# A gated delta-rule layer and its FP4 feed-forward: the first half's outputs inside the recurrence

**Trace summary.** How to read it: one execution, slowest core, us unless ns; L and a number is a source line. 1 busy time by engine, 2 the same in 40 slices (tenths; PEclk the granted TensorE clock), 3 DMA queues, 4 the chain that set the end, 5 groups by cost and what they waited for, 6 DMA issues and landing times.

```text
span 64.6 us, 2201 instructions; the slowest of 8 cores (62.7 to 64.6 us)
## 1 busy us (share of the span) xinstructions
PE 50.1 (78%) x907; PEld 36.0 (56%) x907; DVE 43.0 (67%) x174; ACT 29.3 (45%) x78; POOL 25.6 (40%) x36
## 2 busy tenths in 40 slices
PE   0993869999909998883748995896987979996850
PEld 0520368788709966663416994694611456883640
DVE  4556663994887999990273214799779926999730
ACT  5300401689994313711832803899178445060500
POOL 5030450000276997948949999400400080000000
PEclk9999965557985599999955558999999999999999
DMA  0959870000000000000000000000000000000011
GB/s 0 212 52 290 245 266 27 5 0 0 0 10 0 0 10 0 0 10 0 10 0 15 0 0 10 0 0 0 0 0 0 0 0 10 5 0 0 0 41 41
DMA packets 1306, 2.03 MB, mean 31 GB/s; under 512 B 144, under 2 KB 1168, under 8 KB 1296
## 3 DMA queue, kind: packets, MB, share of 16 engines
q1 hardware_dynamic: 1296, 1.89, 11.7%
HBM read 1.76 MB, written 0.13 MB: 29 GB/s over the span
## 4 chain that ended last, share of the span: by engine, by line
DVE 40%; PE 30%; DMA 7%; ACT 6%; issue 6%; POOL 6%; SPq 1%; DVEq 0%; POOLq 0%; ACTq 0%
DMA first_sb<-first 7%; DVE x L1077 4%; PE bank L722 3%; POOL w_xs L407 3%; PE bank L574 3%; PE bank L829 3%; PE bank L739 3%; PE bank L611 3%; PE bank L614 3%; DVE hh L1187 2%; ACT w_abs L503 2%; PE bank L607 2%; DVE h_xs L1127 2%; DVE w_amax L1006 2%; PE bank L604 1%
## 5 line engine op out<-in xcount | busy, mean ns | idle before, releaser
L585 PE MATMUL bank<-idle_wide 128*128 128x512 f32 (+2 forms) x18 | 9.7, 663 | 3.7 <-DVE idle L854 1.7
L585 PEld LDWEIGHTS bank<-idle_wide 128*128 128x128 f32 x18 | 3.4, 219 | 9.3 <-DVE h L878 2.7
L359 POOL TENSOR_TENSOR r<-var,minus_half 128x2 f32<-128x2 f32 x2 | 1.5, 738 | 10.0 <-DVE var L1177 5.1
L359 POOL TENSOR_TENSOR sc_klen<-sc_n2k,plus_half 128x8 f32<-128x8 f32 x1 | 1.6, 1636 | 8.3 <-DVE sc_n2k L957 8.3
L580 PE MATMUL bank<-idle 128*128 128x256 bf16 x36 | 4.1, 272 | 0.0
L1054 DVE TENSOR_TENSOR state<-grow,bank 128x64 f32<-128x64 f32 x6 | 1.3, 222 | 4.1 <-PE bank L722 4.1
L580 PEld LDWEIGHTS bank<-idle 128*128 128x128 bf16 x36 | 3.5, 98 | 0.7 <-issue 0.2
L574 PE MATMUL bank<-nl,n_low 32*32 32x64 f32 x64 | 2.0, 308 | 1.6 <-DVE n_low L976 1.6
L416 POOL TENSOR_TENSOR w_big<-w_max,w_xs 128x1152 f32<-128x1152 f32 x1 | 2.6, 2617 | 0.9 <-DVE w_max L1048 0.9
L574 PEld LDWEIGHTS bank<-nl,n_low 32*32 32x32 f32 x64 | 1.7, 163 | 1.9 <-ACT taps_v L474 1.9
L574 PE MATMUL bank<-rhs,u_inv 32*32 32x96 f32 x64 | 1.8, 244 | 1.3 <-issue 1.1
(11 more groups left out here) (248 smaller groups left out, 150.3 us busy)
## 6 DMA issues: line engine op xcount, KB each, us to landing
late_sb<-late SPq DMA_DIRECT2D x1, 768.0 KB, 7.3
gate_sb<-gate SPq DMA_DIRECT2D x1, 224.0 KB, 5.9
ln_rows_sb<-ln_rows SPq DMA_DIRECT2D x1, 192.0 KB, 4.3
first_sb<-first SPq DMA_DIRECT2D x1, 151.0 KB, 4.7
const_sb<-const SPq DMA_DIRECT2D x1, 130.0 KB, 4.6
x_sb<-x SPq DMA_DIRECT2D x1, 128.0 KB, 2.4
value_sb<-value SPq DMA_DIRECT2D x1, 128.0 KB, 5.4
out<-out_sb SPq DMA_DIRECT2D x2, 64.0 KB, 1.6
```

What stands on the lines that cost most here:

```text
L359: return pool.tensor_tensor(out, base, exponent, ALU.pow)
L585: mm(bank[:, b, 512 - size:], idle_wide[:, 0:P], idle_wide[:, 0:size], start=True, stop=True)
```

**Old kernel.**

| what | value |
|---|---|
| median of 2 runs | 66.6 us (66.36 to 66.84) |
| the profiled execution: its own time, its span | 66.41 us, 64.6 us |
| spans of the eight cores | 62.7 to 64.6 us |
| granted TensorE clock, mean of a core | 0.864 to 0.887 |

**Reference program.**

```python
xn = layernorm(x_in)
h = rmsnorm(layernorm(xn) * g + b, rms_in_w)
q, k, v = (silu(causal_conv(h @ W)) for W in (Wq, Wk, Wv))   # 4 heads, keys 32 wide, values 64 wide
q = l2norm(q) * 32 ** -0.5; k = l2norm(k)
g = -exp(A_log) * softplus(h @ Wa + dt_bias); beta = sigmoid(h @ Wb)
for t in range(256):                                # state S: 32 x 64 for each head
    S = S * exp(g[t])
    S = S + outer(k[t], (v[t] - k[t] @ S) * beta[t])
    o[t] = q[t] @ S
o = rmsnorm(o, o_norm_w) * silu(h @ Wg)
x1 = xn + o @ Wo
x2 = x_in + x1 + gelu(layernorm(x1) @ W2 + b2)
y = layernorm(x2)                            # then, with FP4 rounding of each operand in blocks of 16:
out = x2 + fp4(silu(fp4(y) @ w_gate.T) * (fp4(y) @ w_up.T)) @ w_down.T
```

**Modification.** Before, one block matmul for each head and chunk formed the products of wk with k_end and a_up; now the blocks lie in a block-diagonal tile ka_square, and one matmul with 128 rows for each head does four chunks. The first half's outputs are formed inside the recurrence from state_wide, a copy of the state spread over the heads' columns, in one matmul for each chunk, and are gated and normed there. The norm's root is taken for each half by itself in five operations of at most two tensors. The norms of q stand ahead of these products. The weights are rounded in thirds and turned behind x1; y's first half is turned and multiplied ahead of its second. TensorE's filler matmuls in front are four where they were two; of the two wide ones after the products with w2, one is left.

```diff
-KEEP = {"first": 2, "h": 36}
+KEEP = {"first": 4, "h": 36}
...
-        ka, k_end, a_up = pair("ka")
+        a_up, k_end = blocks("a_up"), blocks("k_end")
+        ka_square = sb("ka_square", [P, NT, H, 2, P])
...
+            for n in range(1, CT):
+                if n == 1:
+                    pool.wait_ge(grow_ready, 1)
+                else:
+                    pool.wait_ge(state_ready, n - 1)
+                pool.tensor_tensor(state_wide[:, n, :, :], (grow[:, 0, :] if n == 1 else state[:, n, :]).unsqueeze(1).to_broadcast([P, H, VD]),
+                                   spread(const["head_sum"], VD), ALU.mult).then_inc(wide_ready, 1)
+            for j in range(3):
+                of, blocks_of = slice(j * FPAD, (j + 1) * FPAD), slice(j * FPAD // BLOCK, (j + 1) * FPAD // BLOCK)
+                pool.wait_ge(wmax_ready, j + 1)
+                pool.tensor_tensor(w_big[:, of], w_max[:, of], w_xs[:, of], ALU.add).then_inc(wbig_ready, 1)
...
+            def squares(k, src):
+                for c in range(CT):
+                    r = chunk_rows(c)
+                    last = act.activation(ka_square[r, :, :, k, r], src[r, :, :, :], ACT.Copy)
+                return last
+
+            act.wait_ge(square_zero, 2)
+            act.wait_ge(aup_ready, 1)
+            squares(1, a_up).then_inc(square_ready, 1)
...
+            act.activation(spare[:, 2:3], idle[:, 0:1], ACT.Sqrt)
+            act.wait_ge(kend_ready, 1)
+            squares(0, k_end).then_inc(square_ready, 1)
+            for t in range(NT):
+                act.wait_ge(wk_mm, t + 1)
+                act.activation(wk[:, t, :, :].rearrange("p h e -> p (h e)"), bank[:, 4 + t, 0:H * (VD + KD)], ACT.Copy).then_inc(wk_ready, 1)
             act.wait_ge(shift_ready, 1)
             for t in range(NT):
                 act.activation(xn[:, t, :], x[:, t, :], ACT.Identity, bias=shift0[:, t:t + 1], scale=r2x[:, 1, t:t + 1]).then_inc(xn_ready, 1)
 
+            act.wait_ge(grow_mm, 1)
+            act.activation(grow[:, 0:CT, :], bank[:, 4:8, 0:VD], ACT.Copy).then_inc(grow_ready, 1)
+            act.wait_ge(wxs_ready, 1)
+            act.activation(w_abs[:, :], w_xs[:, :], ACT.Abs, scale=LIFT).then_inc(wabs_ready, 1)
+            act.wait_ge(grow_mm, 2)
...
+            act.wait_ge(gated_half, 1)
+            act.activation(osq[:, 0, :, :].rearrange("p h v -> p (h v)"), bank[:, 0, 0:HV], ACT.Square, scale=VD ** -0.5).then_inc(osq_half, 1)
+            act.wait_ge(og_mm, 1)
+            act.activation(ogT[:, 0, :, :].rearrange("p k n -> p (k n)"), bank[:, 1, 0:2 * P], ACT.Copy).then_inc(ogT_ready, 1)
+            act.wait_ge(mo_ready, 1)
+            act.activation(sd_o[:, 0, :], ms_o[:, 0, :], ACT.Sqrt).then_inc(sd_ready, 1)
...
+            turned_weight(0)
+            turned_y(0)
+            turned_weight(1)
             act.wait_ge(r3_ready, 1)
-            for t in range(NT):
-                act.wait_ge(gate_mm, t + 1)
-                act.activation(sg[:, t, :], bank[:, 2 + 2 * t, 0:FFN], ACT.Silu, scale=r_3[:, t:t + 1]).then_inc(sg_ready, 1)
+            gate_of_h(0)
+            turned_y(1)
+            gate_of_h(1)
...
             pe.wait_ge(vtok_ready, NT)
-            pe.wait_ge(kend_ready, 1)
+            pe.wait_ge(qsq_ready, 1)
+            for t in range(NT):
+                last = mm(bank[:, 3, t * H:(t + 1) * H], ksq[:, 1, t * P:(t + 1) * P], const["head_sum"], start=True, stop=True)
+            last.then_inc(ssq_mm, 1)
+            pe.wait_ge(square_ready, 2)
             pe.wait_ge(gend_ready, 1)
 
-            def to_features(t, out, left, right):
+            def across(t):
+
+                for h in range(H):
+                    last = mm(bank[h * KD:(h + 1) * KD, t, 0:2 * P], wk[:, t, h, VD:], ka_square[:, t, h, :, :].rearrange("p k i -> p (k i)"),
+                              start=True, stop=True, tile_position=(0, h * KD))
...
+            def from_state_wide(n):
+                return mm(bank[chunk_rows(n), 0, 0:HV], q_eff[:, n * C:(n + 1) * C], state_wide[:, n, :, :].rearrange("p h v -> p (h v)"),
+                          start=False, stop=True, tile_position=(0, n * C), skip_group_check=True)
...
+            pe.wait_ge(p_ready, 1)
             pe.wait_ge(grow_ready, 1)
             next_state(1, grow[:, 0, :]).then_inc(ps_mm, 1)
+            across(1).then_inc(p_mm, 1)
             pe.wait_ge(state_ready, 1)
             next_state(2, state[:, 2, :]).then_inc(ps_mm, 1)
-            pe.wait_ge(p_ready, NT)
-            pe.wait_ge(qeff_ready, NT)
-            growth(1, bank[:, 0:4, NT * 2 * C - VD:]).then_inc(grow_mm, 1)
+            growth(1).then_inc(grow_mm, 1)
             pe.wait_ge(state_ready, 2)
             next_state(3, state[:, 3, :]).then_inc(ps_mm, 1)
-            pe.wait_ge(qsq_ready, 1)
-            for t in range(NT):
-                last = mm(bank[:, 6, t * H:(t + 1) * H], ksq[:, 1, t * P:(t + 1) * P], const["head_sum"], start=True, stop=True)
-            last.then_inc(ssq_mm, 1)
+            pe.wait_ge(qeff_ready, 1)
+            within_first().then_inc(aw_mm, 1)
+            pe.wait_ge(p_ready, NT)
             pe.wait_ge(state_ready, 3)
             next_state(4, state[:, 4, :]).then_inc(ps_mm, 1)
-            pe.wait_ge(grow_ready, NT)
-            within_chunks(0, range(H)).then_inc(aw_mm, 1)
+            pe.wait_ge(wide_ready, CT - 1)
+            pe.wait_ge(aw_mm, 1)
+            for n in range(1, CT):
+                last = from_state_wide(n)
+            last.then_inc(o0_mm, 1)
             pe.wait_ge(state_ready, 4)
             next_state(5, state[:, 5, :]).then_inc(ps_mm, 1)
-            within_chunks(1, range(H)).then_inc(aw_mm, 1)
+            pe.wait_ge(grow_ready, NT)
+            pe.wait_ge(qeff_ready, NT)
+            within_second(range(H)).then_inc(aw_mm, 1)
             pe.wait_ge(state_ready, 5)
             next_state(6, state[:, 6, :]).then_inc(ps_mm, 1)
-            pe.wait_ge(aw_mm, NT)
-            from_state(1, grow[:, 0, :])
-            for n in range(2, 6):
-                from_state(n, state[:, n, :])
+
+            def turn_outputs(t, b):
+
+                for k in range(2):
+                    last = nc.tensor.transpose(bank[:, b, k * P:(k + 1) * P], og1[:, t, 2 * k:2 * k + 2, :].rearrange("p h v -> p (h v)"), ident)
+                return last
+
+            pe.wait_ge(aw_mm, 2)
+            for n in range(CT, NC - 2):
+                from_state(n)
+            pe.wait_ge(gated_half, 1)
+            turn_outputs(0, 1).then_inc(og_mm, 1)
+            from_state(6)
             pe.wait_ge(state_ready, 6)
-            from_state(6, state[:, 6, :])
-            from_state(NC - 1, state[:, NC - 1, :]).then_inc(o_mm, 1)
-
-            for k in (1, 0):
-                pe.wait_ge(gated_half, 2 - k)
-                for t in range(NT):
-                    last = nc.tensor.transpose(bank[:, 5 - k, t * P:(t + 1) * P], og1[:, t, 2 * k:2 * k + 2, :].rearrange("p h v -> p (h v)"), ident)
-                last.then_inc(og_mm, 1)
-            pe.wait_ge(osq_half, 2)
-            for t in range(NT):
-                for k in (1, 0):
-                    pe.wait_ge(ogT_ready, 2 - k)
+            from_state(7).then_inc(o_mm, 1)
...
+            encode(0).then_inc(enc_mm, 1)
+            pe.wait_ge(gated_half, 3)
+            turn_outputs(1, 2).then_inc(og_mm, 1)
...
-            keep_warm_wide(2, 0, FRONT_JUNK)
+            for j, b in enumerate((6, 7, 1)):
+                pe.wait_ge(wq_ready, j + 1)
+                turn_weight(j, b)
+            keep_warm_wide(1, 0, FRONT_JUNK)
...
+            turn_y(0)
+            gate_product(0)
+            turn_y(1)
+            up_product(0)
+            gate_product(1)
+            up_product(1)
...
+            v.wait_ge(ssq_mm, 1)
+            ts(col(eps_q), bank[:, 3, 0:NT * H], RMS_EPS, KD * RMS_EPS, ALU.add, ALU.mult).then_inc(eps_ready, 1)
             v.wait_ge(geye_ready, 1)
             transitions(0)
+
+            def next_of(n):
+                v.wait_ge(ps_mm, n)
+                tt(state[:, n + 1, :], grow[:, n, :], bank[:, 2, 0:VD], ALU.add).then_inc(state_ready, 1)
+
+            v.wait_ge(grow_ready, 1)
+            next_of(1)
             transitions(1)
-            v.wait_ge(wabs_ready, 1)
-            ts(w_max[:, :], w_abs[:, :], LEAST, None, ALU.max).then_inc(wmax_ready, 1)
-            v.wait_ge(grow_ready, 1)
-            for n in range(1, NC - 1):
-                if n == CT:
-                    v.wait_ge(grow_ready, NT)
-                v.wait_ge(ps_mm, n)
-                tt(state[:, n + 1, :], grow[:, n, :], bank[:, 4 + n % 2, 0:VD], ALU.add).then_inc(state_ready, 1)
-                if n == 5:
-                    v.wait_ge(ssq_mm, 1)
-                    ts(col(eps_q), bank[:, 6, 0:NT * H], RMS_EPS, KD * RMS_EPS, ALU.add, ALU.mult).then_inc(eps_ready, 1)
-
+            next_of(2)
+
+            def floor_of(j):
+                of = slice(j * FPAD, (j + 1) * FPAD)
+                v.wait_ge(wabs_ready, 1)
```

(169 more changed lines are left out.)

120 lines of the change are left out of this document (51 added, 69 removed).

**Predicted.** One chain alternating between TensorE and VectorE was taken to bound the kernel where the change acts, transfers playing no part. 66.6 - 0.8 + 0.4 - 0.2 = 66.0; less throttling may give 0.2 more: 65.8 us, range 64.4 to 67.3.

**Outcome.** The edit cost 4.6% of the run time.

The changed kernel takes 70.5 us (median of 11 runs, 69.26 to 70.97) against 67.13 us of the kernel before (10 runs, 66.04 to 67.90): 1.0465 times the time, 95% interval 1.0373 to 1.0557, slower. The profiled execution took 69.64 us at a span of 67.3 us. For the changed kernel that is 70.15 us (median of 6). The kernel before was timed again beside the experiments: 66.27 us (median of 8) beside the first four, 65.5 us (1 run) beside the last two, while 70.15 us and the ratio of 1.0465 make 67.0 beside the changed kernel. So the ratio to the kernel before, where there is one, compares two groups better than microseconds do.

A forecast was written before the change was run, and what follows sets the result against it.

The forecast's parts named there:

- counted GpSimd as off the path: Weights in thirds: three wide products, estimate 2 us, added to GpSimd, which was done 5 us before it was needed.
- State products and grow, 0.8 us earlier: Recurrence: grow ahead of w_abs 0.3 us, query norms moved net 0.7, 0.2 lost in fill steps; outputs about 0.8 earlier.
- a less throttled recurrence: Recurrence on TensorE: with fewer instructions, less throttling may give 0.2 us more, taking 66.0 to 65.8 us.
- The 128-row matmuls over different columns: Products with the wide state and across: four matmuls should overlap; 0.2 us of loss counted for the fill steps.
- The norm in two halves costs 0.4 us: VectorE's root taken twice in five steps, once in four before; less early work, the stretch to x1 grows about 0.4 us.
- y's first half turned early, 0.2 us gained: Behind x1: first half's Silu may start 0.5 us sooner; second half's gated product, queued on ScalarE, gains only 0.2 us.
- The fillers in front end in time: Front of the kernel: the two extra fillers should end before the first transposes.
- The way to 68 us: Strongest way to the other side: 128-row matmuls do not overlap and added fillers hold up the front, together 68 us.

The follow-up runs named there:

- the first four: Changed kernel with, singly: norm written with scalar 1.0 (69.4 us); GpSimd rounding one third (66.65); two front fillers (69.19, 69.66); no wide fillers behind w2 products (70.1).
- the last two: Changed kernel with the norm's ss_o, ms_o and zz_o in PSUM (66.6 us), and the same with two front fillers instead of four (66.25 and 66.31 us).

**Why the prediction was wrong.**

The prediction was 65.8 us (range 64.4 to 67.3), with no change the likeliest; 70.5 us came, 1.0465 times the kernel before.

**The main cause** is that the norm's small operations on VectorE, each reading two tensors from SBUF, stood still until the GpSimd operation beside them ended. Operations of 0.16 us took up to 0.98 us, and the stretch from the last state products to the last x1 (the sum with the projected outputs) took 8.39 us instead of 6.11 (median of the cores). The five held operations on core 7 add up to 2.7 us over their usual 0.16. With these tensors in PSUM and all the work kept the stretch took 5.66 us, and the kernel 66.6 us where the changed one takes 70.15; with two thirds of GpSimd's rounding left out, 5.77 and 66.65 us. Writing the same operations in another form, still from SBUF, left 8.37 us and 69.4 us. The kernel before, timed beside each group of runs, took about 67.0, 66.27 and 65.5 us, so the ratios to it compare better: the changed kernel is at 1.0465, the one with less rounding at 1.0023 (0.9956 to 1.009) and the one with the norm in PSUM at 1.017 (66.6 and 65.5 us, one run of each). So the holds are worth about 3.0 us where GpSimd's work is left out, and 2.0 where the tensors lie in PSUM, which rests on single runs. The Trainium skill's page "SBUF — State Buffer", section "SBUF: two separate sides", says that a VectorE operation with two SBUF inputs and a GpSimd operation that reads SBUF share one pair of ports as an exclusive lock, held for the whole instruction. By that rule the trace agrees in five pairs of ends within 0.03 us.

**The step that failed** was the one that counted GpSimd as off the path: the new wide products were said to cost it about 2 us more, harmless, since it was done 5 us before its weights were needed. It cost more: GpSimd was busy 30.5 us instead of 25.6 (1.9 us for the wide states, 1.9 for zeroing ka_square, 1.2 for rounding in thirds). The slack was smaller than said, 1.9 to 4.0 us from the last rounding to the first turning of the weights before, but it was real, for in neither kernel did TensorE wait for the weights. What failed is the inference from it: where GpSimd's work lies in time matters to VectorE as well. In the kernel before, its last rounding ended at 38.99 us on core 7 and the root began at 39.55, just behind. In the changed one GpSimd ended at 44.34 us on that core and the root began at 39.12; measured from the first transpose, the root came 1.8 us earlier and GpSimd's end 4.0 us later. The other seven cores show the same order: the root 0.41 to 1.10 us behind GpSimd's end before, 5.0 us or more ahead of it after.

Point by point:

- *State products and grow, 0.8 us earlier.* Too small: from the first transpose to grow 22.97 us became 22.33, and from grow to the last state products 7.00 became 5.56, 2.1 us in all. The second part is the clock's more than the new order's, and so luck for this term. In that stretch the eight cores were granted 0.50 to 0.67 before and 1.00 after. Two cores with the new code, one in the kernel without wide fillers behind the products with w2 and one in that with the norm in PSUM and two fillers in front, had 0.56 there and took 7.71 us, where the cores before took 6.60 to 7.73. The prediction had 0.2 us for a less throttled recurrence. The 128-row matmuls over different columns did overlap: four of them took 0.64 us.
- *The norm in two halves costs 0.4 us.* The stretch grew by 2.28 us. Without the holds the ten steps cost nothing: 5.66 to 5.77 us against 6.11.
- *y's first half turned early, 0.2 us gained.* Lost instead: the first gate product came 1.92 us after the rounded y (yq), not 1.08, and the rounded gated product (hq) of the first half 5.79 us after the gated product (hh), not 5.25. Both are taken up below the list.
- *The fillers in front end in time.* They didn't: four of them, in 7.44 us with the two that follow, ended at 9.17 us on core 7, and the first transpose started 0.8 us later in the median core. With two instead of four it started at 7.90 us again (8.30 with the norm in PSUM, where four gave 8.48). A gain in time is not shown: that kernel took 69.4 us (2 runs), and so did one with four fillers and the same holds timed beside it.
- *The way to 68 us* named matmuls that don't overlap, and late fillers; the late fillers happened and the other did not, and the result came from neither.

**What followed from the holds.** While VectorE was held, TensorE had almost nothing to do; its granted clock fell to 0.50 behind that, and the turning of the weights and the wide fillers, both ahead of y in its list, ran at that level. The windows of core 7 of the changed kernel (us; busy us and instructions of TensorE, its weight loads, VectorE, ScalarE and GpSimd; granted clock, DMA share, GB/s):

```profile
40.00:44.00 4.00, 1.01 (x12) 0.70 (x10) 3.90 (x11) 2.08 (x5) 3.77 (x5) 1.00 0.00 0
44.00:48.00 4.00, 1.92 (x7) 1.40 (x8) 3.54 (x16) 0.56 (x2) 0.94 (x2) 0.58 0.02 4
48.00:52.00 4.00, 4.00 (x14) 2.78 (x14) 3.29 (x16) 3.09 (x11) 0.14 (x1) 0.56 0.01 2
```

The same windows and core with the norm's tensors in PSUM:

```profile
40.00:44.00 4.00, 2.23 (x13) 1.85 (x14) 3.36 (x17) 0.79 (x4) 2.79 (x4) 0.93 0.01 4
44.00:48.00 4.00, 4.00 (x10) 2.07 (x9) 3.43 (x17) 3.65 (x13) 0.00 (x0) 0.65 0.01 2
48.00:52.00 4.00, 3.46 (x12) 1.75 (x11) 1.70 (x6) 1.48 (x6) 1.56 (x3) 1.00 0.00 0
```

So the clock fell there too, but it was full from 48 us on and not from 52. The gate product came 1.35 us after yq, so about 0.6 of the 0.84 us lost hang on the holds too. Without the wide fillers between the products with w2 and y's first transpose, holds kept, it came after 0.96 us, but the clock stayed at 0.52 from 52 to 56 us (core 4), hh took 3.07 us more instead of 1.72, and the kernel was no faster (70.1 us, 1 run): the fillers were not the fault.

**What the order of y costs.** From hh to hq of the first half 5.79 us stand in every variant of the changed kernel that kept its fillers, against 5.25 before: hh of the second half starts 1.58 us after that of the first on core 7 (56.06 and 57.64), where it was 1.05 (52.23 and 53.28), and VectorE takes it ahead of the first half's scales. In the changed kernel it stands idle for 0.44 us ahead of the second hh, until the second up product ends; before, it did not. In TensorE's list the second half's turn and both its products now stand behind the first half's. No run put the old order back.

The stages' differences add up to 2.3 us (their sum, after less before); the ratio of the times makes 3.1 us of 67.13, and the profiled executions differ by 3.2. 0.5 us of that lie outside the slowest core's span (2.3 us of the time where it was 1.8), and where they come from stays open. With the norm in PSUM the stages add up to 1.2 us less than before, yet the time was not below that of the kernel before (66.6 and 65.5 us, one run of each). The times are those of the slowest core, the stages those of the median one; what else stands between them is open too.

**What to carry to other kernels.**

Before work is moved forward on VectorE or back on GpSimd, lay the two timelines over each other: slack of one says nothing of its neighbour, and a VectorE operation with both tensors in SBUF can cost what is left of the longest GpSimd operation beside it. A duration that varies sixfold for one shape, and ends with another engine's instruction, is a hold; it counts as busy and no wait shows it. The cure seen here that keeps all the work is one operand in PSUM; it cost the small operations nothing (0.16 to 0.17 us), but PSUM room had to be made for it. And compare a stage's length only at the same granted clock: one that looked 1.4 us shorter was no shorter where the clock was low.

**What the runs showed of the hardware.**

- The hold doesn't go by the opcode: TENSOR_TENSOR and SCALAR_TENSOR_TENSOR of 128x4 both took 0.98 us under a w_r of 0.99 to 1.00 us, and the TENSOR_TENSOR 0.16 to 0.17 us with one tensor in PSUM under the same w_r. A reciprocal and a head's addition, with one large tensor from SBUF each, took their usual 0.17 and 0.35 us.
- The lower clock can follow from a stall elsewhere: with TensorE busy 1.01 us of 4 on core 7, the next two windows of 4 us were granted 0.58 and 0.56; with 2.23 us busy, 0.65 and 1.00. The Trainium skill's page "TensorE: Matmul & The Clock Gate", section "What's actually happening", says that activity releases the throttle. The changed kernel agrees: TensorE was busy 4.00 us of 4 from 48 to 52 us, and the next window was granted 1.00. In the kernel before the same core was busy 4.00 us from 32 to 36 us, mostly with 32x32 blocks, and was still granted 0.50 in the next window, so there the busy time doesn't show it.
- GpSimd's price for thirds: w_r took 2.62 us for 128x1152 and 3 x 1.00 us in thirds, so 0.4 us for the split of that operation.
